# A macaron block with a scanned attention: order of the work around the first leaf, clearing by ScalarE, three places for a, and a fixed place for TensorE's wait

### What does this kernel compute?

```python
def step(carry, qkv):
    A, M = carry                       # both 128x128 per batch
    q, k, v = qkv
    s_t = jnp.sum(k * q, axis=-1, keepdims=True)
    u = k / (jnp.linalg.norm(k, axis=-1, keepdims=True) + EPS)
    Au = jnp.einsum('bij,bj->bi', A, u)
    denom = 1.0 + jnp.sum(u * Au, axis=-1, keepdims=True)
    A = A - jnp.einsum('bi,bj->bij', Au, Au) / denom[..., None]
    z = Au / denom
    M = M + jnp.einsum('bi,bj->bij', v, s_t * z)
    return ((A, M), jnp.einsum('bij,bj->bi', M, q))
...
x = x + 0.5 * _L0_ffn_ref(_layernorm(x), W1, b1, W2, b2)   # ternary weights, exact gelu
x = x + _L0_attn_ref(_layernorm(x), Wq, bq, Wk, bk, Wv, bv, Wo, bo)
x = x + 0.5 * _L0_ffn_ref(_layernorm(x), W1, b1, W2, b2)
```

### What does the change do?

Seven things move. The last two gram sums (prefix) go from behind VectorE's feed-forward loop into its last round. The first half of the key product of block 14 goes behind the diagonal product of leaf 0. ScalarE's squares and scaling of the last key block go one part earlier, and the reciprocal of its norms from pivot 12 to pivot 10. The blocks above the diagonal of T are cleared by three ScalarE copies, one each in rounds 1 to 3, in place of three DMAs. The loads of a (aT) have three places in place of two. The first loads of u are issued ahead of the last stores of the first feed-forward. And ahead of TensorE's wait for the turned leaf, in both factorisations, the instruction stream is aligned so that the wait stands at place 128 of a block of 256 instructions; padding that this needs is branched over.

```diff
@@ sync of the feed-forward
         store_u(E - 2, sp)
-        store_a(E + 1, sp)
-        store_u(E - 1, sp)
         sp.wait_ge(xl_done, NBLOCK)
         sp.wait_ge(turned[1], 32 * NBLOCK // 2)
         sp.wait_ge(y_done, BT * (NBLOCK - 1))
+        e.inverse.load_u(sp, 0)
+        store_a(E + 1, sp)
+        store_u(E - 1, sp)
@@ vector of the feed-forward
+                if f == 5 and n == NALL - 1:
+                    prefix(E - 2, v)
...
             on(n - 1, row_stats, BT - 1)
+            if n == NALL - 1:
+                prefix(E - 1, v)
             on(n - 1, aggregate)
-        prefix(E - 2, v)
-        prefix(E - 1, v)
@@ last_tensor
             turn_a(E, pe, 1)
-            product(E, pe, 0)
             pe.wait_ge(kk_done, NSUM)
         elif part == 1:
+            product(E, pe, 0)
             product(E, pe, 1)
@@ last_scalar
         elif part == 2:
             copy_uT(E, act)
+            squares(E + 1, act)
         elif part == 3:
-            squares(E + 1, act)
+            scale_u(E + 1, act)
         else:
-            scale_u(E + 1, act)
             copy_uT(E + 1, act)
@@ last_vector
-        elif pivot == 12:
+        elif pivot == 10:
             invert(E + 1, v)
@@ factorise
-        aT = [sb(f"aT{s}", [P, HC, DC, P], F32, "raw") for s in range(2)]
+        NA = 3
+        aT = [sb(f"aT{s}", [P, HC, DC, P], F32, "raw" if s < 2 else "last") for s in range(NA)]
@@ sync of factorise
         def load(n):
-            s = n % 2
+            s = n % NA
             keys.a_stored(sp, n)
-            if n > 1:
-                sp.wait_ge(v_made, n - 1)
+            sp.wait_ge(v_made, n - NA + 1)
             sp.dma_start(aT[s][:], m.aT[n]).then_inc(a_in[s], 16)
...
-        def clear():
-            for i in range(NW - 1):
-                zeros = c.ident[block_of(i), after(i)]
-                sp.dma_start(m.T[block_of(i), :, after(i)],
-                             zeros.unsqueeze(1).to_broadcast([W, NP, P - W * (i + 1)])).then_inc(stored, 16)
...
-        if first:
-            load_u(0)
...
-                    if n + 2 < NSTEP:
-                        load(n + 2)
+                    if n + NA < NSTEP:
+                        load(n + NA)
                     store_v(n)
                     if n < 2:
                         keys.last_sync(sp, n)
-                    if n == QV_OF[1][0]:
-                        keys.all_stored(sp)
-                        clear()
@@ scalar of factorise
+        def clear(i):
+            zeros = c.ident[block_of(i), after(i)]
+            copy(m.T[block_of(i), :, after(i)], zeros.unsqueeze(1).to_broadcast([W, NP, P - W * (i + 1)])
+                 ).then_inc(cleared, 1)
...
+            if first and 0 < r < NW:
+                clear(r - 1)
             for what, n in beside(r):
@@ tensor of factorise, finish_diagonal
             emptied_of(pe, k, "panel")
+            pe.addr_align(256, offset=128, max_nops=0)
             pe.wait_ge(turned, r)
```

More of the change, by code:

```diff
@@ L908, in factorise @@
     e.rows_in = [stored] * 4 if first else [sem(f"last_rows_in{q}") for q in range(4)]
-    e.stored, e.all_stored = stored, 16 * (8 * NW + (NW - 1 if first else 0))
+    e.stored, e.all_stored = stored, 16 * 8 * NW
     if first:
         w_in = sem("wqv_in")
-        a_in = [sem(f"aT_in{s}") for s in range(2)]
+        a_in = [sem(f"aT_in{s}") for s in range(NA)]
         u_in = sem("uT_in")
@@ L920, in factorise @@
         dots_done = sem("dots_done")
+        cleared = sem("T_cleared")
         rows_kept = sem("dots_rows_kept")
@@ L996, in beside, with load_u @@
         return zip_longest(fills_of(r), QV_OF[r] if first and r < NW else ())
+    def load_u(sp, r):
+        if r and QV_OF[r]:
+            sp.wait_ge(dots_done, sum(1 for y in QV_OF[:r] if y))
+        for n in QV_OF[r]:
+            keys.u_stored(sp, n)
+            sp.dma_start(uT[:, slot(n)], uT_v[n]).then_inc(u_in, 16)
     def first_loads(sp):
@@ L1002, in first_loads @@
         sp.dma_start(bq[:], a["bqkv"][0:H].rearrange("(p o) -> p o", o=1)).then_inc(w_in, 16)
-        for s in range(2):
+        for s in range(NA):
             keys.a_stored(sp, s)
@@ L1077, in sync @@
                 if first and r < NW:
-                    load_u(r)
+                    load_u(sp, r)
             if r == NW and e.early is not None:
@@ L1416, in qv @@
         def qv(n):
-            s = n % 2
-            pe.wait_ge(a_in[s], 16 * (n // 2 + 1))
+            s = n % NA
+            pe.wait_ge(a_in[s], 16 * (n // NA + 1))
             if n:
@@ L1493, in factorise @@
     if first:
-        e.first_loads = first_loads
+        e.first_loads, e.load_u = first_loads, load_u
     if not first:
@@ L2058, in keys_and_inverses @@
         sizes = {"Y": NW * NQ * P * 4, "raw": 16384, "Z": NQ * P * 4, "u": 14336, "q": 14336,
-                 "last": 26624}
+                 "last": 31744}
         at = nc.sbuf_base + -nc.sbuf_base % 32
```

### Where does the old version spend its time?

One profiled execution on the slowest core, in us unless ns is written; L12 is line 12 of the kernel. 1 busy time (PEld: TensorE's weight loads), 2 busy tenths in 40 slices (PEclk: granted clock), 3 DMA queues, 4 the chain that ended last, 5 costly groups with the idle time before them and its releaser, 6 DMA issues.

```text
span 1108.5 us, 28517 instructions
## 1 busy us (share of the span) xinstructions
PE 940.0 (85%) x11675; PEld 724.5 (65%) x11675; DVE 792.9 (72%) x2503; ACT 532.3 (48%) x1093; POOL 301.5 (27%) x256
## 2 busy tenths in 40 slices
PE   4799999999985877577899546692799999999998
PEld 1467777777773756465797435582667777777766
DVE  6877777777667897968359797886366666566663
ACT  4678788787733133112226212101175666566574
POOL 4345353535210000000000000000664654546340
PEclk9999999999998788778999686896799999999999
DMA  5353547545236463244443000057542433424231
GB/s 154 67 133 98 152 114 191 119 138 139 85 120 191 124 138 104 59 118 115 109 130 106 3 3 4 4 155 155 152 91 73 106 96 82 120 67 106 57 77 58
DMA packets 185522, 113.98 MB, mean 103 GB/s; under 512 B 85808, under 2 KB 178352, under 8 KB 184752
## 3 DMA queue, kind: packets, MB, share of 16 engines
q1 hardware_dynamic: 168496, 95.38, 34.1%
q10 hardware_dynamic: 16896, 16.78, 4.9%
HBM read 49.16 MB, written 37.75 MB: 78 GB/s over the span
## 4 chain that ended last, share of the span: by engine, by line
PE 32%; DVE 15%; issue 2%; DMA 1%; POOL 1%; ACT 1%; SPq 0%; DVEq 0%; ACTq 0%; POOLq 0%
PE ldl_work L2027 10%; PE ldl_work L2015 10%; DVE ldl_lane_matrix L1151 6%; DVE ldl_rank_one L1148 4%; DVE lane_rows L1133 2%; PE ldl_work L1999 2%; DVE ldl_lane_dinv L1136 2%; PE ldl_work L1594 2%; PE ldl_work L1604 1%; PE ldl_work L1982 1%; PE ldl_work L1990 1%; PE ldl_work L1983 1%; PE ldl_work L1969 1%; PE ldl_work L1411 1%; PE ldl_work L1404 1%
## 5 line engine op out<-in xcount | busy, mean ns | idle before, releaser
L1780 POOL TENSOR_TENSOR T<-T,out_bv_rows 128x512 f32<-128x512 f32 x16 | 20.3, 1272 | 430.5 <-DMA out_bv_rows<-in_bqkv 424.3
L445 DVE TENSOR_TENSOR ffn_h_rest<-ffn_ps_h,ffn_h_high 128x512 f16<-128x512 f32 x128 | 86.2, 684 | 56.1 <-ACT ffn_ps_h L616 55.6
L615 ACT ACTIVATE ffn_h_high<-ffn_ps_h,b_columns 128x512 f16<-128x512 f32 x128 | 87.9, 687 | 64.6 <-PE ffn_ps_h L694 64.1
L2027 PE MATMUL ldl_work<-w_ternary,ldl_panels 128*128 128x256 f16 x512 | 118.2, 273 | 0.0
L708 PE MATMUL ffn_ps_y<-w_ternary,ffn_h_rest 128*128 128x256 f16 x512 | 117.8, 273 | 0.0
L708 PE MATMUL ffn_ps_y<-w_ternary,ffn_h_high 128*128 128x256 f16 x512 | 117.8, 273 | 0.0
L694 PE MATMUL ffn_ps_h<-ffn_xT_high,w_ternary 128*128 128x512 f16 x256 | 98.7, 385 | 11.8 <-DVE ffn_h_rest L445 11.8
L694 PE MATMUL ffn_ps_h<-ffn_xT_rest,w_ternary 128*128 128x512 f16 x256 | 98.3, 384 | 0.0
L2015 PE MATMUL ldl_work<-out_xT_high,w_ternary 128*128 128x512 f16 x256 | 97.0, 379 | 0.0
L2015 PE MATMUL ldl_work<-out_xT_rest,w_ternary 128*128 128x512 f16 x256 | 97.0, 379 | 0.0
L1928 ACT ACTIVATE ldl_work<-ldl_work,b_columns 128x512 f32<-128x512 f32 x128 | 84.2, 658 | 0.0
(11 more groups left out here) (215 smaller groups left out, 2301.3 us busy)
## 6 DMA issues: line engine op xcount, KB each, us to landing
ffn_x<-in_x SPq DMA_DIRECT2D x16, 512.0 KB, 4.7
x_scratch<-ffn_x_out ACTq DMA_DIRECT2D x16, 512.0 KB, 3.3
aT_scratch<-ffn_aT SPq DMA_DIRECT2D x16, 512.0 KB, 5.0
inv_aT<-aT_scratch SPq DMA_DIRECT2D x16, 512.0 KB, 4.9
ldl_panels<-uT_scratch SPq DMA_DIRECT2D x32, 256.0 KB, 2.9
T<-x_scratch SPq DMA_DIRECT2D x16, 512.0 KB, 3.8
uT_scratch<-ffn_uT SPq DMA_DIRECT2D x16, 256.0 KB, 5.3
inv_uT<-uT_scratch SPq DMA_DIRECT2D x16, 256.0 KB, 4.1
```

What stands on the lines that cost most here:

```text
L445: nc.vector.tensor_tensor(hl[n % 2][:, f], ps_h[f % 3][:], hh[n % 2][:, f], ALU.subtract).then_inc(hl_done, 1)
L615: nc.scalar.activation(hh[n % 2][:, f], ps_h[f % 3][:], ACT.Gelu, bias=c.b1[:, f:f + 1])
L2027: ins = nc.tensor.matmul(ps_y[t % 2], part[k % 2][:, f, t * P:(t + 1) * P], c.w2[:, f], start=(f == 0 and part is hh), stop=(f == FC - 1 a ...
```

### How fast was the old version?

| | us |
|---|---|
| median of 3 runs (lowest, highest) | 1112.4 (1110.78, 1113.61) |
| the profiled execution's own time | 1110.24 |
| its span | 1108.5 |
| busy in the span: TensorE, VectorE, ScalarE, GpSimd | 940.0, 792.9, 532.3, 301.5 |

### Faster or slower?

Change in run time: -1.7%.

| | before | after |
|---|---|---|
| median (lowest, highest) of 4 runs, us | 1111.59 (1110.24, 1113.61) | 1092.51 (1092.18, 1095.34) |
| span of the profiled execution, us | 1108.5 | 1090.7 |
| busy: TensorE, VectorE, ScalarE, GpSimd, us | 940.0, 792.9, 532.3, 301.5 | 929.8, 793.3, 543.3, 301.1 |

The ratio is 0.9832, 95% interval 0.9809 to 0.9856: 19.1 us faster by the medians, 17.8 us by the spans of the two profiled executions. The forecast was 1101.0 us, between 1095.5 and 1107.0 us: the direction was right, the size too small by 8.5 us.

The account below looks back on a forecast made before the run. Two places of the first stage were taken to set the time: the handover to leaf 0 and the norms wait inside it. 3.3 + 5.2 + 3.8 - 1 = 11.3 us, from 1112.4 to 1101.0 us, range 1095.5 to 1107.0 us.

Parts of the forecast that it names:

- The start of leaf 0: Handover to leaf 0, first stage: earlier sums and the later half key product remove VectorE's whole idle time, 3.28 us.
- The wait for the norms inside leaf 0: Inside leaf 0: squaring the last keys before the panel copies removes nearly all of VectorE's 5.19 us wait.
- The breaks at the handovers: TensorE between first-stage leaves: a fixed place for the wait wins back half of 7.56 us of breaks, 3.8 us.
- The clearing on ScalarE: Clearing falls into ScalarE's idle time while TensorE sums the dots: 0 us.
- The second stage: Second factorisation: hardly any such break there, so the forced place may lose some 1 us in all.
- The strongest rival of the prediction: Forced place makes 2.41 us breaks at six handovers, 14.5 us: 1110.8 us, no change; within 0.3% was given 0.07.

### Why was the prediction right in direction and too small?

The kernel became 19.1 us faster by the medians (1111.59 to 1092.51 us), 17.8 us by the profiled spans; 11.3 us had been forecast. Outright, by the spans: 8.3 us of it were gained before and inside the first leaf, where the dependent work of VectorE starts 3.08 us earlier and takes 5.26 us less, and 8.57 us at the three handovers between leaves of the first stage, where TensorE's instruction stream no longer breaks off and TensorE no longer comes late. All else adds 0.9 us. Of the 6.5 us between 11.3 and 17.8 us the handovers make 4.8 us (3.8 us forecast, 8.57 us measured) and the second stage 1.3 us (a loss of 1 us forecast, a gain of 0.31 us measured).

**The start of leaf 0: right.** 3.28 us had been put down to VectorE's idle time ahead of the first take, by moving the last sums forward and half a key product back. The take came 3.08 us earlier; 0.90 us of idle time is left. TensorE's wait of 2.06 us for VectorE's sum before the last gram is gone, and it waits 0.35 us for a sum ahead of the diagonal product. This part was read from the two traces and not run alone.

**The wait for the norms inside leaf 0: the size right, the reason wrong.** 5.19 us had been forecast and the leaf became 5.26 us shorter. But the step said that ScalarE squares the last keys too late because of its order, and that squaring them earlier brings the norms in time. With the old order put back alone the kernel took 1093.19 us and VectorE did not wait. ScalarE reached its squares late before because they stood behind the third projection, whose load was issued at 333.94 us, behind six loads of u that took 4.14 us of the queue; the projection waited 4.21 us. With the u loads back in their place, two places for a, and the old order, the wait for the norms came back at 5.69 us and the kernel took 1099.79 us. With those loads back but the new order kept the wait was gone, yet the kernel took 1097.76 us: TensorE's projections then ended behind the leaf, and the handover behind it rose from 5.81 to 12.31 us. By the traces the first stage, from the first take on, was then only 0.6 us shorter than with the old order (194.99 against 195.60 us, and 189.04 us in the changed kernel); the medians lie 2.0 us apart (1097.76 and 1099.79 us), but behind the last leaf alone the execution with the old order took 2.4 us more, with the clock lower for 10 us there (0.58 against 0.82). So what the order alone gains is given back almost in full inside the first stage; what pays is that the loads are issued early. With two places for a and all else as changed the first stage was as fast as with three (188.99 us), so of the load changes the move of the u loads suffices beside the new order. Whether the third place alone would suffice too was not run.

**The breaks at the handovers: the step that failed.** A break is time in which TensorE stands still in the middle of a run of matmuls and the profile shows nothing that it waits for. The prediction took half of the 7.56 us of breaks as gained, 3.8 us, by putting TensorE's wait for the turned leaf at a fixed place; the half was a guess at a share. The breaks fell from 7.56 to 0.40 us, so the term was 7.2 us. With the alignment taken out alone the kernel took 1099.18 us and 4.09 us of breaks stood at the three handovers; with the wait at place 0 in place of 128 it took 1100.48 us, and every one of six handovers broke off ahead of its last matmul, 9.5 us in all. So the place is a cause by itself, worth 3.7 us here (4.09 - 0.40). It is the cause at the third handover, where 3.75 us of breaks before were 3.78 us without the alignment. The other 3.5 us, at the first two handovers, went without it (3.81 us before, 0.31 us without the alignment). There TensorE had waited 1.59 us for the first leaf and not at all for the second, and without the alignment it waited 7.95 and 4.80 us. The next transfer of instructions (last section: such a break ended 1.20 to 1.58 us after one) then began 1.18 and 2.15 us after that wait's end, where before it had begun 2.74 and 3.98 us after the first multiplication behind the wait. The same dependence shows from the other side: with the loads put back and TensorE 3 us late at the first wait, breaks of 2.15 and 1.44 us stood there in spite of the alignment. The prediction treated the breaks and the early loads as two separate terms; the runs show that the one hangs on the other. By what path is open: before, from that multiplication to that transfer, the 16 DMA engines were also busy for 0.67 and 0.94 of the time, against 0.00 and 0.06 without the alignment, so the transfer may have come late through this traffic as well as through TensorE's lateness. No run separates the two.

**TensorE's lateness at the second handover: missing in the sum.** Before, the second leaf was turned at 419.22 us and TensorE's first multiplication with it (L1404) began only at 420.67 us, right behind the last projection; in the other handovers it began 0.31 us after the transpose started. After, it begins 0.22 or 0.23 us after, at each. Over the three handovers that is 2.07 - 0.67 = 1.4 us, and with the 7.2 us of breaks it makes the 8.57 us. The prediction spoke of the projections beside leaf 0 alone and put nothing down for those beside leaf 1. TensorE was early there in the kernel with two places for a and the u loads behind the stores (8.14 us of waiting) and in the one without the alignment (4.80 us), so neither explains it; of the diff the clearing is left, and the moves ahead of leaf 0. Before, on SyncE's queue and on TensorE:

```profile
398.91 10.83 SPq L1062 DMA_DIRECT2D T<-ident  x3
```

```profile
409.36 0.26 PE L1391 MATMUL inv_work<-inv_panel_done,inv_panel_over_d 32*32 32x32 f32 x2 [4.53 <-issue]
...
416.97 1.98 PE L1422 MATMUL inv_ps_q<-inv_aT,inv_wqv 128*128 128x512 f32 x4 [0.95 <-DMA inv_aT<-aT_scratch]
```

Issuing the three clearing DMAs took 10.83 us; in that time TensorE stood 4.53 us without a recorded reason, the projection behind it took 3.78 us at a granted clock of 0.50 where the same matmuls took 1.98 us after, and TensorE then waited 0.95 us for a load. All of this is gone after. But not all of the 4.53 us is the clearing's. With the clearing on ScalarE and only the alignment taken out, TensorE broke off one matmul further on for 1.94 us:

```profile
391.73 1.31 PE L1391 MATMUL inv_work<-inv_panel_done,inv_panel_over_d 32*32 32x32 f32 x127
394.98 0.21 PE L1391 MATMUL inv_work<-inv_panel_done,inv_panel_over_d 32*32 32x32 f32 x1 [1.94 <-issue]
```

With the alignment the 128 matmuls run through. So some 2.6 us of the 4.53 us (4.53 - 1.94) go with the clearing DMAs and the rest with the alignment. The clearing was not put back alone, so it stands as a cause by this and by elimination only.

**The clearing on ScalarE: right.** Its copies take 5.32, 3.62 and 1.91 us and lie in ScalarE's idle time; it waits 7.45, 7.06 and 6.23 us for TensorE behind them. Nothing had been put down for it.

**The second stage: wrong by sign.** A loss of 1 us had been expected from the forced place, since the second factorisation hardly showed such breaks; the stage became 0.31 us shorter, and without the alignment its last three stretches between leaves were 1.3 us longer in all.

The strongest rival of the prediction, a break of 2.41 us at each of six handovers, did not happen at place 128; at place 0 smaller ones did, of 1.3 to 2.0 us each, and that kernel took 1100.48 us.

### What carries over to other kernels?

Where an engine stands still in the middle of a straight run of instructions with nothing to release it, count the instructions between such breaks and see whether a transfer on the instruction queue ends shortly before each break does (1.20 to 1.58 us here): if so, try the engine's own wait at another place (at the three handovers of the first stage place 128 left 0.40 of 7.56 us of breaks, place 0 had 5.24 us), and see to it that the engine reaches that wait early, since one without the other gave only part of the gain: 4.09 us of breaks stood there without the alignment, 3.59 us at the first handover alone where TensorE came 3.0 us late. Before reordering an engine because a result of its comes late, follow the wait back to the queue that issued the load: here six loads in front of one load took 4.14 us of the queue, and the reordering alone shortened a leaf and lost nearly all of it at the next handover (12.31 us in place of 5.81 us). Terms that share a wait do not add up one by one.

### What did the runs show of the hardware that was not expected?

Where two breaks follow each other closely they lie 127 or 128 matmuls apart, each matmul with a weight load: seven of the 17 distances between one break and the next before, and none of the others is shorter. The page of the profile has a queue for instructions, before and after:

```profile
q8 instruction: 92, 1.51, 0.6%
...
q8 instruction: 96, 1.57, 0.6%
```

Every transfer on it is 16,384 bytes, and 92 blocks of 256 instructions are 23,552, close to TensorE's 23,350 matmuls and weight loads (twice 11,675). All 113 breaks of more than 0.15 us that the eight traces put down to issue on TensorE ended 1.20 to 1.58 us after such a transfer had ended. The transfers had begun 2.2 to 3.5 us before the break ended. That the breaks are waits for instructions is read from this; the profile names no releaser.

The traces also show what the alignment puts into TensorE's stream, and that a break goes with the place. The line of the alignment, L1404, runs as one NOP of 13 ns and one branch at each of the six handovers, and a kernel without it has no branch on TensorE; the branch took 0.18 to 2.86 us in the changed kernel, ahead of the wait. The rest of the padding is passed over: with 96 transfers in place of the 92 of the kernel without the alignment, the trace has 28,516 instructions against 28,510, six NOPs and six branches more and six semaphore instructions fewer. From the first weight load of L1407, which waits for the turned leaf, the breaks inside L1414 stand ahead of the 385th instruction at place 128 (0.22 and 0.18 us, at two handovers) and ahead of the 513th at place 0 (all six), counted with the weight loads and the one semaphore instruction between. Added to the place, 384 and 512 instructions both end at 512, twice 256.

Not every transfer goes with a break: there were 18 breaks to 92 transfers before, 12 to 96 after. Where short 32x32 matmuls run at some 16 ns each (128 in 2.04 us), a break took up to 2.41 us at the handovers before and up to 2.15 us after a late start.

What the place of the wait changes is when the next transfer begins. With the wait at place 128 one transfer had begun before the wait ended, and the next began 1.65 to 1.80 us after its end at all six handovers of the changed kernel. With the wait at place 0 one had begun before the end too, but the next began 4.09 to 4.20 us after it, when the last 128 matmuls, which start 3.11 us after it, were already running, and these then broke off for 1.3 to 2.0 us. The moment at which a transfer is asked for is not recorded.
